# Three of four natural tiles as split 512-wide operands, one buffer of high parts, and a last strip in two banks

## The diff under test

Tile 0 of each block alone stays an fp32 product; tiles 1, 2 and 3 are split and meet e as 512-wide operands. The high parts of the three tiles have one buffer (three tiles) where there were two (of two tiles each), so `n_high` waits for the wide products of the block before; it, and in the first blocks `t_wide`, move half a block later. e is laid out for this (1 of 4 tiles plain, 3 of 4 split). The additions of h0 to x, five in a row before, go one by one between later `n_low` steps. In the last strip blocks alternate between two banks, the second being `t_ps`, and blocks 0, 2, 4 and 6 of it are split as the earlier strips are; `tF` has a place of its own, and the strip has both `tF` and the split tT. Addresses in SBUF move accordingly (left out here).

```diff
@@ -23,6 +23,7 @@
 NBLK = NB * NB
 NU_A = 2 * NBLK
 LAST = NBLK - NB
+SPLIT_LATE = (0, 2, 4, 6)
 SLOTS = 13
 RING = 10
 NAT = 4
...
@@ -176,16 +178,16 @@
         xc2 = at("xc2", PART0 + 22528, [P, 2, TB, D])
 
         vw = at("vw", VW0, [P, NT, 2 * P], F32R)
-        e_hl = at("e_hl", VW0, [P, NT // 2, P], F32R)
-        evec = at("evec", VW0 + 10240, [P, NT // 2, D])
-        e_tmp = at("e_tmp", ETMP0, [P, NT // 2, D])
+        e_hl = at("e_hl", VW0, [P, 3 * NB, P], F32R)
+        evec = at("evec", VW0 + 15360, [P, NB, D])
+        e_tmp = at("e_tmp", ETMP0, [P, 3 * NB, D])
         nat = at("nat", NAT0, [P, NAT, TB, RB])
         n_lo = at("n_lo", NAT0, [P, NAT, TB, RB], F32R)
-        n_hi = at("n_hi", NHI0, [P, 2, 2, RB], F32R)
+        n_hi = at("n_hi", NHI0, [P, 3, RB], F32R)
         tS = at("tS", TS0, [P, RB])
 
         tT = at("tT", TT0, [P, 2, TB, P], F32R)
-        tF = at("tF", TT0 + 2048, [P, TB, D])
+        tF = at("tF", TF0, [P, TB, D])
         sqa = at("sqa", TT0, [P, TB, D])
         sqb = at("sqb", TT0 + 1024, [P, TB, D])
 
...
@@ -232,6 +234,7 @@
         ptr = ctx.enter_context(nc.psum_tensor("ptr", [P, RB], F32))
         t_of = [t_acc[:, b, 0:TB * D].rearrange("p (k d) -> p k d", d=D) for b in range(2)]
         w_ps = t_acc[:, 1, :]
+        acc_of = [acc, t_ps]
         turned_ps = acc[0:D, :]
         pd_row = psT[:, 0, 0:NT]
 
...
@@ -271,6 +274,17 @@
         def f32(ap):
             return ap.bitcast(F32)
 
+        def bank_of(s):
+            return acc_of[s % 2 if s >= LAST else 0]
+
+        def is_split(p):
+            return p < 2 * LAST or (p - 2 * LAST) // 2 in SPLIT_LATE
+
+        SPLIT_PAIRS = [p for p in range(NU_A) if is_split(p)]
+
+        def splits(p):
+            return sum(is_split(q) for q in range(p + 1))
+
         def slot_read(eng, s):
             eng.wait_ge(strip_used, 2 * s + 2)
 
...
@@ -378,14 +392,15 @@
             g.tensor_copy(r_B[:, 0:D], halves[:, 0, :]).then_inc(consts, 1)
             g.tensor_tensor(r_B[:, 2 * D:3 * D], halves[:, 1, :], halves[:, 1, :], ALU.add).then_inc(consts, 1)
             for o in range(NO):
-                mine = slice(4 * o, 4 * o + 4)
-                scaled = tmpw[:, :, :].rearrange("p (a b c) d -> p b a (c d)", b=2, c=2)
-                plain = h0[:, octet(o), :].rearrange("p (a b c) d -> p b a (c d)", b=2, c=2)
+                mine = slice(6 * o, 6 * o + 6)
+                scaled = tmpw[:, :, :].rearrange("p (a m) d -> p a m d", m=TB)
+                plain = h0[:, octet(o), :].rearrange("p (a m) d -> p a m d", m=TB)
                 pool.wait_ge(w_scaled, o + 1)
-                g.tensor_tensor(evec[:, mine, :].rearrange("p (a c) d -> p a (c d)", c=2), scaled[:, 0], plain[:, 0],
+                g.tensor_tensor(evec[:, 2 * o:2 * o + 2, :], scaled[:, :, 0, :], plain[:, :, 0, :],
                                 ALU.add).then_inc(e_ready, 1)
-                g.tensor_tensor(e_tmp[:, mine, :].rearrange("p (a c) d -> p a (c d)", c=2), scaled[:, 1], plain[:, 1],
-                                ALU.add).then_inc(e_ready, 1)
+                g.tensor_tensor(e_tmp[:, mine, :].rearrange("p (a c) d -> p a (c d)", c=3),
+                                scaled[:, :, 1:TB, :].rearrange("p a c d -> p a (c d)"),
+                                plain[:, :, 1:TB, :].rearrange("p a c d -> p a (c d)"), ALU.add).then_inc(e_ready, 1)
                 pool.wait_ge(e_hi, o + 1)
                 g.tensor_tensor(e_hl[:, mine, D:P], e_tmp[:, mine, :], f32(e_hl[:, mine, 0:D]),
                                 ALU.subtract).then_inc(e_split, 1)
...
@@ -464,15 +479,15 @@
                 act.dma_start(par[:, n, :], v.rearrange("(a n) -> a n", a=1).to_broadcast([P, 2])).then_inc(par_in, 16)
 
             def e_high(o):
-                mine = slice(4 * o, 4 * o + 4)
+                mine = slice(6 * o, 6 * o + 6)
                 act.wait_ge(e_ready, 2 * o + 2)
                 a.activation(e_hl[:, mine, 0:D], e_tmp[:, mine, :], ACT.Copy).then_inc(e_hi, 1)
 
             def n_high(s):
                 act.wait_ge(nat_in[s % NAT], 16 * (s // NAT + 1))
-                if s >= 2:
-                    act.wait_ge(nat_used, s - 1)
-                a.activation(n_hi[:, s % 2, :, :], nat[:, s % NAT, 2:4, :], ACT.Copy).then_inc(n_hi_ready, 1)
+                if s:
+                    act.wait_ge(nat_used, s)
+                a.activation(n_hi[:, :, :], nat[:, s % NAT, 1:TB, :], ACT.Copy).then_inc(n_hi_ready, 1)
 
             def t_copy(J):
                 act.wait_ge(nat_used, NB * J + NB)
...
@@ -484,7 +499,9 @@
                 act.wait_ge(t_row, J + 1)
                 if J >= 2:
                     act.wait_ge(strip_used, 20 * (J - 1))
-                a.activation(tT[:, J % 2, :, 0:D] if J < NB - 1 else tF[:, :, :], t_of[J % 2], ACT.Copy).then_inc(t_hi, 1)
+                a.activation(tT[:, J % 2, :, 0:D], t_of[J % 2], ACT.Copy).then_inc(t_hi, 1)
+                if J == NB - 1:
+                    a.activation(tF[:, :, :], t_of[J % 2], ACT.Copy).then_inc(t_hi, 1)
 
             def turn_copy(u):
                 s, h = divmod(u, 2)
...
@@ -499,10 +516,11 @@
 
             def hi_a(p):
                 s, h = divmod(p, 2)
+                n = splits(p) - 1
                 act.wait_ge(turned, p + 1)
-                if p >= HA:
-                    act.wait_ge(strip_used, p - HA + 1)
-                a.activation(hiA[:, p % HA, :, :], aT[:, s % SLOTS, 2 * h:2 * h + 2, :], ACT.Copy).then_inc(hi_ready, 1)
+                if n >= HA:
+                    act.wait_ge(strip_used, SPLIT_PAIRS[n - HA] + 1)
+                a.activation(hiA[:, n % HA, :, :], aT[:, s % SLOTS, 2 * h:2 * h + 2, :], ACT.Copy).then_inc(hi_ready, 1)
 
             def square(o):
                 act.wait_ge(xc_ready, o + 1)
...
@@ -537,14 +555,14 @@
                     if o == 0:
                         n_high(0)
                 else:
-                    n_high(o - 1)
                     turn_copy(2 * o - 2)
                     h0_copy(o, 1)
                     turn_copy(2 * o - 1)
+                    n_high(o - 1)
                 if o:
                     e_high(o - 1)
             for u in range(2 * NO - 2, 2 * LAG):
-                if u % 2 == 0:
+                if u % 2 == 1:
                     n_high(u // 2)
                 turn_copy(u)
                 if u == 2 * NO - 2:
...
@@ -585,7 +603,7 @@
                 if n >= HB:
                     act.wait_ge(b_used, n - HB + 1)
                 elif n < HB - 1:
-                    act.wait_ge(strip_used, 2 * LAST + 1)
+                    act.wait_ge(strip_used, NU_A)
                 else:
                     act.wait_ge(h_row, NB)
                 a.activation(hiB[:, (n + 1) % HB, :, :], blkT[:, slot, :, :], ACT.Copy).then_inc(b_hi, 1)
...
@@ -627,10 +645,12 @@
                 if p % 20 == 0 and p < NU_A:
                     t_high(p // 20)
                 mid_act(u)
-                if p + 1 < 2 * LAST:
+                if p + 1 < 2 * LAST + 2 and is_split(p + 1):
                     hi_a(p + 1)
+                if 2 * LAST + 2 <= p + 2 < NU_A and is_split(p + 2):
+                    hi_a(p + 2)
                 if u < NU_A:
-                    if u % 2 == 0:
+                    if u % 2 == 1:
                         n_high(u // 2)
                     turn_copy(u)
                 if u % 20 == 0 and u <= NU_A:
...
@@ -677,7 +697,7 @@
             def n_low(s):
                 dve.wait_ge(n_hi_ready, s + 1)
                 dve.wait_ge(transposed, 2 * s + 2)
-                v.tensor_tensor(n_lo[:, s % NAT, 2:4, :], nat[:, s % NAT, 2:4, :], f32(n_hi[:, s % 2, :, :]),
+                v.tensor_tensor(n_lo[:, s % NAT, 1:TB, :], nat[:, s % NAT, 1:TB, :], f32(n_hi[:, :, :]),
                                 ALU.subtract).then_inc(n_lo_ready, 1)
 
             a1(0)
...
@@ -700,20 +720,17 @@
                     n_low(st - 4)
                 if 0 <= st - 2 < NO:
                     a4(st - 2)
-            for o in range(NO):
-                v.tensor_tensor(xin[:, octet(o), :], xin[:, octet(o), :], h0[:, octet(o), :],
-                                ALU.add).then_inc(part_ready, 1)
 
             def lo_a(p):
                 s, h = divmod(p, 2)
-                dve.wait_ge(hi_ready, p + 1)
+                dve.wait_ge(hi_ready, splits(p))
                 if h == 0:
                     block_stored(dve, s)
                 v.tensor_tensor(loA[:, s % SLOTS, 2 * h:2 * h + 2, :], aT[:, s % SLOTS, 2 * h:2 * h + 2, :],
-                                f32(hiA[:, p % HA, :, :]), ALU.subtract).then_inc(lo_ready, 1)
+                                f32(hiA[:, (splits(p) - 1) % HA, :, :]), ALU.subtract).then_inc(lo_ready, 1)
 
             def t_low(J):
-                dve.wait_ge(t_hi, J + 1)
+                dve.wait_ge(t_hi, J + 1 if J < NB - 1 else NB + 1)
                 v.tensor_tensor(tT[:, J % 2, :, D:P], t_of[J % 2], f32(tT[:, J % 2, :, 0:D]), ALU.subtract).then_inc(t_split, 1)
 
```

(66 more changed lines are left out.)

## The program it belongs to

```python
h = relu(layernorm(x))
e = concat(u(h), i(h))             # e = h + p * (diag * h) @ W, one W for rows below 2048, one above
g = adj @ (adj.T @ e)
x = x + layernorm(g) * gamma + beta + h
h = relu(layernorm(x))
T0 = h;  T1 = adj @ T0;  T2 = 2 * adj @ T1 - T0;  T3 = 2 * adj @ T2 - T1
x = x + T0 @ w[0] + T1 @ w[1] + T2 @ w[2] + T3 @ w[3] + bias
```

## Baseline

| | before |
|---|---|
| median of 3 runs | 1274.21 us (1273.99 to 1276.49) |
| the profiled execution, its own time | 1274.86 us |
| its span | 1273.1 us |
| TensorE busy over the span | 1215.9 us (96%) |
| VectorE busy | 954.8 us (75%) |
| ScalarE busy | 924.2 us (73%) |
| stretch 300 to 400 us: TensorE, VectorE, ScalarE busy | 100.00, 70.22, 80.90 us |
| the same stretch: DMA share, granted clock of TensorE | 0.95, 1.00 |
| stretch 640 to 680 us: TensorE, VectorE, ScalarE busy | 33.27, 16.51, 8.14 us |

### Profiler output for the unedited kernel

How to read it: one execution, slowest core, us unless ns; L and a number is a source line. 1 busy time by engine, 2 the same in 40 slices (tenths; PEclk the granted TensorE clock), 3 DMA queues, 4 the chain that set the end, 5 groups by cost and what they waited for, 6 DMA issues and landing times.

```text
span 1273.1 us, 18159 instructions
## 1 busy us (share of the span) xinstructions
PE 1215.9 (96%) x7193; PEld 1016.8 (80%) x7193; DVE 954.8 (75%) x797; ACT 924.2 (73%) x866; POOL 121.5 (10%) x120
## 2 busy tenths in 40 slices
PE   5889999999999999999988799999999999999998
PEld 4778888888988888888833567788888888887776
DVE  4336676766776676767635998999887888999997
ACT  3557878887888788788723777877776677777885
POOL 1330000000000000000001033422223200000000
PEclk9989999999999999999999799999999999999999
DMA  7579999999999999999754599999999899999995
GB/s 217 198 296 413 381 340 353 350 352 340 347 361 343 347 348 359 337 355 347 289 192 180 201 424 402 389 396 392 383 362 359 329 355 361 411 417 420 421 421 234
DMA packets 106184, 436.68 MB, mean 343 GB/s; under 512 B 14669, under 2 KB 14709, under 8 KB 66165
## 3 DMA queue, kind: packets, MB, share of 16 engines
q1 hardware_dynamic: 105360, 434.45, 89.0%
q0 software_dynamic: 384, 1.05, 0.2%
q10 hardware_dynamic: 356, 0.02, 0.0%
HBM read 328.01 MB, written 107.48 MB: 342 GB/s over the span
## 4 chain that ended last, share of the span: by engine, by line
PE 88%; DVE 7%; DMA 2%; ACT 1%; issue 1%; SPq 0%; POOL 0%; DVEq 0%; ACTq 0%
PE psT L863 14%; PE t_acc L865 11%; PE accs L1011 7%; PE accs L1013 7%; PE accs L1012 7%; PE acc L905 7%; PE acc L906 7%; PE accs L1008 7%; PE accs L1009 6%; DVE loB L781 5%; PE t_ps L876 4%; PE t_ps L877 4%; PE acc L903 3%; PE fin L1034 1%; PE t_acc L935 1%
## 5 line engine op out<-in xcount | busy, mean ns | idle before, releaser
L781 DVE TENSOR_TENSOR loB<-blkT,hiB 128x2048 fp32r<-128x2048 f32 x210 | 480.3, 2341 | 27.5 <-ACT hiB L591 27.2
L591 ACT ACTIVATE hiB<-blkT 128x2048 fp32r<-128x2048 f32 x210 | 391.5, 1910 | 22.3 <-PE accs L1013 20.4
L863 PE MATMUL psT<-ident,nat 128*128 128x128 f32 x1600 | 345.1, 279 | 2.3 <-DMA nat<-in_adj 2.3
L498 ACT ACTIVATE aT<-psT 128x1024 f32<-128x1024 f32 x200 | 204.4, 1022 | 123.6 <-PE psT L863 123.2
L712 DVE TENSOR_TENSOR loA<-aT,hiA 128x1024 fp32r<-128x1024 f32 x180 | 219.9, 1222 | 90.2 <-ACT hiA L505 90.2
L865 PEld LDWEIGHTS t_acc<-evec,nat 128*128 128x128 f32 x1600 | 238.5, 196 | 17.5 <-issue 0.2
L865 PE MATMUL t_acc<-evec,nat 128*128 128x64 f32 x1600 | 250.6, 252 | 0.0
L863 PEld LDWEIGHTS psT<-ident,nat 128*128 128x128 f32 x1600 | 234.4, 171 | 11.5 <-DMA nat<-in_adj 2.9
L1008 PE MATMUL accs<-hiB,vw 128*128 128x512 f32 x440 | 183.5, 417 | 15.6 <-DVE loB L781 13.0
L505 ACT ACTIVATE hiA<-aT 128x1024 fp32r<-128x1024 f32 x180 | 189.2, 1051 | 0.0
L1009 PE MATMUL accs<-loB,vw 128*128 128x512 f32 x440 | 176.7, 401 | 0.0
(11 more groups left out here) (115 smaller groups left out, 1096.2 us busy)
## 6 DMA issues: line engine op xcount, KB each, us to landing
blkT<-scr SPq DMA_DIRECT2D x210, 1024.0 KB, 7.2
nat<-in_adj SPq DMA_DIRECT2D x100, 1024.0 KB, 7.4
scr<-aT SPq DMA_DIRECT2D x100, 1024.0 KB, 7.2
xin<-in_x SPq DMA_DIRECT2D x5, 256.0 KB, 8.3
pscr<-xin SPq DMA_DIRECT2D x1, 1280.0 KB, 9.7
part<-pscr SPq DMA_DIRECT2D x1, 1280.0 KB, 5.3
result<-outacc POOLq DMA_DIRECT2D x8, 128.0 KB, 6.1
result<-outacc SPq DMA_DIRECT2D x2, 128.0 KB, 2.0
```

What stands on the lines that cost most here:

```text
L591: a.activation(hiB[:, (n + 1) % HB, :, :], blkT[:, slot, :, :], ACT.Copy).then_inc(b_hi, 1)
L781: v.tensor_tensor(loB[:, slot, :, :], blkT[:, slot, :, :], f32(hiB[:, (n + 1) % HB, :, :]), ALU.subtract).then_inc(b_lo, 1)
L863: turned_tile = tp(psT[:, 2 * (u % 2) + kk, m * P:(m + 1) * P], tile, ident[:, :])
```

## A guess before measuring

TensorE sets the pace in the steady stretch before the change; afterwards VectorE's chain was expected to delay its wide products. Sum: 1274.2 + 28 (blocks) - 9 (last strip) - 2 (head) = 1291, about 1292 us; range 1266 to 1302.

## On the chip

The edit cost 2.4% of the run time.

The changed kernel takes 1304.41 us (median of 4 runs, 1303.21 to 1307.28); the kernel before took 1274.25 us beside it. The ratio is 1.0235 with a 95% interval of 1.0223 to 1.0248: 30 us slower.

A forecast was written before the change was run, and what follows sets the result against it.

The forecast's parts named there:

- Each block gets about 0.32 us longer through VectorE's chain: Steady blocks: add plus longer low parts delay the wide products; +0.2, +0.46 and -0.34 make +0.32 us per block.
- The single buffer of high parts has room: Steady blocks: ScalarE may refill the one buffer after the wide products, over 2 us before VectorE wants it.
- 89 blocks give +28 us: Steady stretch, blocks 11 to 99 of the first pass: +0.32 us per block, times 89 blocks, +28 us.
- Nothing for the changes of strip: Changes of strip in the first pass: the forecast's sum had no term for them.
- Spreading the head additions gives perhaps 2 us: Head of the kernel: spreading the additions of h0 to x saves perhaps 2 us.
- Two banks and four split blocks in the last strip give 9 us: Last strip: two banks remove ten waits of 0.87 us, four split blocks save some TensorE time; 9 us in all.
- The strongest way to the other side: Steady blocks: VectorE's chain hidden, 0.22 us per block gained (-20 us), 11 us elsewhere, 1243 us; faster 0.14.

## Looking back

### Why the prediction missed its range, though its direction and main cause held

The main cause of the 30 us is a wait of TensorE for VectorE in each of 89 steady blocks. After a block's second product pair VectorE adds the bank to hacc and then forms the low parts of three tiles, 1.75 us instead of 1.22 for two, and only then may TensorE start the wide products, while the change left TensorE just a turn pair and a product pair, 2.16 us, to fill that time. The block takes 6.28 us instead of 5.94. Shown from both sides: with the wide products placed half a step later and nothing else changed, the block took 5.68 us and the kernel 1262.5 instead of 1304.4; with the low parts of two tiles only, in the old place, the block took 5.73 us, the kernel 1254.3, and TensorE's waits for the low parts fell from 97 (36.1 us) to 6 (3.1 us).

The forecast was 1292 us, 1266 to 1302; measured were 1304.4. Two steps failed: the changes of strip were put at nothing (they cost 6.5 us), and the head was forecast to gain where the same change moved a store into its way (3.5 us off). Without either one of these misses the time would have stayed inside the range.

- *Each block gets about 0.32 us longer through VectorE's chain: the mechanism right, the number in part by luck.* It was 0.34, but two terms missed and nearly cancelled. The chain from the start of the add to the start of the wide products took 2.41 us (430.59 to 433.00) where 2.5 was worked out, so it grew by 0.11 and not by 0.2. The wide products grew by 0.58 us (0.93 to 1.51) and not by 0.46, as the second issues 0.34 us behind the first. The low parts took 1.75 us where 1.78 was worked out. "VectorE: DVE Perf Modes" in the Trainium skill (section "The TRN2 errata — SBUF-src ops pay a fixed extra latency per instruction") gives an fp32 tensor_tensor add of N elements (N + 151)/0.96 ns, which makes an estimate of 1757 ns for 1536; the trace agrees for this subtraction, mean 1758 ns.
- *The single buffer of high parts has room: right.* They were ready 1.2 us before VectorE used them, and both runs named above cured the wait with the one buffer kept. The 102 us that ScalarE waits for that buffer cost nothing.
- *89 blocks give +28 us: right for the blocks.* They account for 89 x 0.34 = 30 us. The stretch from the end of the first strip's t to that of the last grew by 46.8 us, though; the next two points hold the rest.
- *Nothing for the changes of strip: a step that failed, and the larger one.* The eight changes add 0.8 us each, 6.5 us in all. There the split of tT stands between the add and the low parts, and since the change moved the high parts ahead of ScalarE's copy of tT, VectorE also waits for that copy (3.2 us in all eight). Before, both were hidden: the wide products of such a block waited for nothing. This is read from the traces; no run takes it away alone.
- *Spreading the head additions gives perhaps 2 us: the other step that failed.* The head did get shorter by 9.7 us up to the first t_rows (how much of it by the spreading, no run shows), but the same change moved the issue of the store of the head sum to the eleventh block. It went out at 95.7 us, took 11.2 us, and held VectorE's first copy into hacc until 107.0 and TensorE for 9.2 us. The prediction passed over this moved store. With the store issued by GpSimd at 89.2 us instead, the copy came at 101.1 and the kernel took 1298.8 us. In the net, the head gave next to nothing: the copy had come at 107.8 in the kernel before.
- *Two banks and four split blocks in the last strip give 9 us: right in size.* From the last t_rows to the second layer the time fell by 8.8 us. The waits that the second bank was to remove are gone (7.8 us in nine before). But three new ones came, 5.0 us in all, the longest 3.1: TensorE waits for the add before the products of the layernorm (`h_rows`), and the sum had no term for them. No run took this part alone.

The second layer took 568.8 us before and after, so nothing was given back there. With the measured terms the sum is 1274.2 + 30.3 (blocks) + 6.5 (changes of strip) - 0.5 (head, 9.2 less 9.7) - 8.8 (last strip) + 2 (a short stretch at the lower clock, told below) = 1304 us. Of the 13 us between the forecast's sum and the measured time, 6.5 are the changes of strip, 3.5 the head with the lower clock, 2.3 the blocks. The strongest way to the other side, a hidden chain with the gain of 0.22 us per block, did not come about in the changed kernel; but it is what the kernel with the wide products placed later shows, at 5.68 us for 5.94.

### What to carry to other kernels

When work moves to a busier place, look not at busy shares (VectorE stood at 73% in the steady stretch) but at the chain between two points where the engine that sets the pace hands over and takes back: a lighter pace-setter and a longer chain both eat the same slack. Here there were 0.4 us of it (the low parts ended at 429.00 and the wide products started at 429.47 in the kernel before, less 0.06 for the hand-over); TensorE got 0.34 us lighter and the low parts 0.53 longer, which leaves the 0.46 us by which the wide products start too late. "PSUM — Partial Sum Buffer" in the Trainium skill (section "Engine vs sequencer instructions") calls the queues of ScalarE and VectorE strictly first in, first out; the trace agrees: the high parts were ready 1.2 us before the low parts started, and for half of that time VectorE stood idle, as the add ahead of them still waited for its products. Here the wait was cured by giving the waiting engine more of its own work first: one moved call turned 30 us lost into 12 us gained. And read every moved wait and transfer in a diff as a term of its own: one moved store cost as much as the head had won.

### What the runs showed of the hardware

The granted clock of TensorE fell after the 9.2 us wait for the head sum. In the timeline after, products at the full clock issue 0.23 us apart; those behind the wait are 0.42 to 0.43 us apart, the lower of the two levels; the granted clock was 0.55 from 107.8 to 113.5 us and 1.00 from there to 120:

```profile
107.87 0.77 PE L929 MATMUL acc<-hiA,tT 128*128 128x512 f32 x1 [9.23 <-DVE hacc L741]
108.43 0.63 PE L930 MATMUL acc<-loA,tT 128*128 128x512 f32 x1
...
113.73 0.47 PE L929 MATMUL acc<-hiA,tT 128*128 128x512 f32 x1
114.04 0.40 PE L930 MATMUL acc<-loA,tT 128*128 128x512 f32 x1
```

By 113.7 us the full clock is back; the ten products from 107.87 on cost about 2 us more than at 0.23 us each. With the store issued by GpSimd a shorter wait, of 2.8 us ahead of t_rows (to 92.65), was also followed by the lower level: the granted clock was 0.50 from 94.9 to 98.0 us. The wait of some 0.5 us in every steady block had no such effect: the clock stood at 1.00 from 200 to 600 us. Nor did memory traffic hold the shorter block: with the low parts of two tiles the DMA share was 0.98 at 360 GB/s from 300 to 400 us, and TensorE was busy in 99.1 of these 100 us, in blocks of 5.73 us.
